# Folding an expert bias into the last row of the up-projection weight

### What is the reference?

```python
h = jnp.einsum('td,edh->teh', xf, w1) + b1      # E = 8, D = 128, H = 256
h = _ln(h, ln1_g, ln1_b)
h = jax.nn.gelu(h, approximate=False)
y = jnp.einsum('teh,ehd->ted', h, w2) + b2
out = jnp.einsum('ted,te->td', y, combine)
out = _ln(out + xf, ln_g, ln_b)
```

### What was edited?

The up-projection becomes one matmul a bank. Its left operand is `xT_one`, a ScalarE copy of the transposed tokens whose row 127 is one. In the weight, row 127 is overwritten with the bias, and the old row 127 is subtracted from rows 0 to 126 on GpSimd. The tokens leave the layer norm without gain and bias (those of layer 2's closing norm come later), so each token's 128 values sum to zero, and x[127] = -(x[0] + ... + x[126]). The old row is loaded once more, repeated over all partitions. Besides, the last `transpose1` is issued ahead of the last `down1` but one.

```diff
+        xT_one = [sb(f"xT_one{b}", [D, S]) for b in range(B)]
+        wu1_last = late(0, E1 * H1, "p (e n) -> p e n", e=E1)
...
                 if w == 0:
                     pe.wait_ge(max_done, 4 * HEADS)
-                    pe.wait_ge(ld["wu1"], 16)
-                    pe.wait_ge(bu1_ready, 16 * PARTS)
-                    pe.wait_ge(ones_ready, 1)
+                    pe.wait_ge(wu1_ready, E1)
+                    pe.wait_ge(ld["bu1"], 16)
+                    pe.wait_ge(ones_ready, B)
+                if i == 0:
+                    pe.wait_ge(xT_one_ready, b + 1)
...
-                    mm(o, xT["f1"][b][:, t * 128:(t + 1) * 128],
-                       wu1_sb[:, 2 * i:2 * i + 2, :].rearrange("p e n -> p (e n)"), start=True, stop=False)
-                    last = mm(o, ones_parts[:, 0:128], bu1_rows[:, 2 * i * H1:(2 * i + 2) * H1], start=False, stop=True)
+                    last = mm(o, xT_one[b][:, t * 128:(t + 1) * 128],
+                              wu1_sb[:, 2 * i:2 * i + 2, :].rearrange("p e n -> p (e n)"), start=True, stop=True)
...
             transpose1(1, 2)
+            transpose1(1, 3)
             down1(1, 2)
-            transpose1(1, 3)
             down1(1, 3)
...
+            def with_one(b):
+
+                act.wait_ge(xT_ready["f1"], b + 1)
+                act.wait_ge(ones_ready, B)
+                act.copy(xT_one[b][0:REST, :], xT["f1"][b][0:REST, :]).then_inc(xT_one_ready, 1)
...
+                (32, lambda: with_one(0)),
                 (32, lambda: gate_exponential(1, 0)),
...
             normalise1(0, 2)
+            with_one(1)
             gate_exponential(1, 1)
...
-            def bias_split1():
...
+            def less_last_row(e):
+
+                pool.wait_ge(ld["wu1"], 16)
+                pool.wait_ge(ld["wu1_last"], 16)
+                pool.tensor_tensor(wu1_sb[0:REST, e, :], wu1_sb[0:REST, e, :], wu1_last[0:REST, e, :], ALU.subtract)\
+                    .then_inc(wu1_ready, 1)
...
+                *[(21 + e, lambda e=e: less_last_row(e)) for e in range(E1)],
...
             sp.dma_start(wu1_sb[:, :, :], wu1).then_inc(ld["wu1"], 16)
+            sp.dma_start(wu1_last[:, :, :], wu1[REST:D].to_broadcast([D, E1, H1])).then_inc(ld["wu1_last"], 16)
             sp.dma_start(wd1_sb[:, :, :], wd1.rearrange("(t p) d -> p t d", p=128)).then_inc(ld["wd1"], 16)
             q_out(3)
             q_in(3, every, q_stacked[3])
+            sp.wait_ge(ld["wu1"], 16)
+            sp.dma_start(wu1_sb[REST:D, :, :].rearrange("p e n -> p (e n)"),
+                         bu1.rearrange("(o p) c -> o (p c)", o=1)).then_inc(ld["bu1"], 16)
```

More of the change, by code:

```diff
@@ L97, in attention_ffn_kernel @@
         wu1_sb = experts_w[:, 0:E1 * H1].rearrange("p (e n) -> p e n", e=E1)
-        bu1_sb = sb("bu1_sb", [128, E1 * H1 // 128])
         wd1_sb = experts_w[:, E1 * H1:2 * E1 * H1].rearrange("p (t d) -> p t d", t=2 * E1)
@@ L107, in attention_ffn_kernel @@
         minus_half = sb("minus_half", [128, 4])
-        ones_parts = sb("ones_parts", [PARTS, 128], BF16)
         zero = sb("zero", [128, 1])
-        bu1_part = sb("bu1_part", [128, PARTS, E1 * H1 // 128], BF16)
-        bu1_rest = sb("bu1_rest", [128, E1 * H1 // 128])
-        bu1_rows = ctxT_sb[0:PARTS].rearrange("p b k -> p (b k)").bitcast(BF16)
         k_full = [early[:, i * S2:(i + 1) * S2] for i in range(4)]
@@ L157, in attention_ffn_kernel @@
         xT["a1n"], xT["f1"] = xT["a0"], xT["f0"]
+        REST = D - 1
+        xT_one = [sb(f"xT_one{b}", [D, S]) for b in range(B)]
         r_exp = sb("r_exp", [128, QT, E0])
@@ L201, in attention_ffn_kernel @@
         ld = {n: sem(f"ld_{n}") for n in ("ctx0", "ctx1", "x", "aw0", "aw1", "col", "row", "ident", "mask_q", "mask_k",
-                                          "router", "wg0", "wu0", "wd0", "sel", "wu1", "bu1", "wd1")}
+                                          "router", "wg0", "wu0", "wd0", "sel", "wu1", "wu1_last", "bu1", "wd1")}
         consts_ready = sem("consts_ready")
@@ L215, in attention_ffn_kernel @@
         sel_ready = sem("sel_ready")
-        bu1_split = sem("bu1_split")
-        bu1_ready = sem("bu1_ready")
+        wu1_ready = sem("wu1_ready")
+        xT_one_ready = sem("xT_one_ready")
         k_proj = sem("k_proj")
@@ L1472, in _ @@
             pool.memset(minus_half[:, :], -0.5).then_inc(half_ready, 1)
-            pool.memset(ones_parts[:, :], 1.0).then_inc(ones_ready, 1)
             pool.memset(max_part[:, :, :, :], 0.0).then_inc(parts_zeroed, 1)
@@ L1480, in _ @@
             pool.wait_ge(half_ready, 2)
-            pool.wait_ge(ones_ready, 1)
             pool.wait_ge(parts_zeroed, 1)
@@ L1488, in _ @@
             pool.tensor_copy(idb[:, :], idf[:, :]).then_inc(consts_ready, 1)
+            for b in range(B):
+                pool.memset(xT_one[b][:, :], 1.0).then_inc(ones_ready, 1)
             for l in range(2):
@@ L1567, in _ @@
                 (12, lambda: k_split(3, 2)),
-                (12, lambda: bias_split1()),
                 (13, lambda: root("f0", 0)),
@@ L1658, in _ @@
             sp.dma_start(tie_f[:, :, :], ties.to_broadcast([128, E0, E0])).then_inc(ld["router"], 16)
-            sp.dma_start(bu1_sb[:, :], bu1).then_inc(ld["bu1"], 16)
             sp.dma_start(wg0_sb[:, :], wg0).then_inc(ld["wg0"], 16)
@@ L1667, in _ @@
             k_out(3)
[L1669 to L1674, removed]
             sp.wait_ge(scores_ready, HEADS)
```

### What does the profiler show before the change?

How to read it: one execution, slowest core, us unless ns; L and a number is a source line. 1 busy time by engine, 2 the same in 40 slices (tenths; PEclk the granted TensorE clock), 3 DMA queues, 4 the chain that set the end, 5 groups by cost and what they waited for, 6 DMA issues and landing times.

```text
span 283.4 us, 5162 instructions
## 1 busy us (share of the span) xinstructions
PE 241.9 (85%) x1678; PEld 142.3 (50%) x1678; DVE 199.5 (70%) x605; ACT 157.4 (56%) x222; POOL 75.3 (27%) x223
## 2 busy tenths in 40 slices
PE   2799899999868969689897789999998899898970
PEld 1564445555435547467675333444444355555770
DVE  6849956767666555897748976777787448888954
ACT  6593977667636633623233454767768535727460
POOL 4561432665221001002101340212222204523321
PEclk9999999999999997999999757999999999999997
DMA  7489799301200287000060900500000000000000
GB/s 230 152 217 232 184 202 290 95 14 45 60 0 0 58 150 131 0 0 0 3 163 6 292 6 23 144 3 1 2 0 2 1 2 1 0 0 2 21 0 19
DMA packets 18490, 19.51 MB, mean 69 GB/s; under 512 B 2008, under 2 KB 16192, under 8 KB 18120
## 3 DMA queue, kind: packets, MB, share of 16 engines
q1 hardware_dynamic: 17888, 18.25, 25.6%
q10 hardware_dynamic: 576, 0.94, 1.0%
HBM read 14.98 MB, written 4.19 MB: 68 GB/s over the span
## 4 chain that ended last, share of the span: by engine, by line
PE 63%; DVE 18%; issue 7%; ACT 7%; DMA 2%; DVEq 1%; POOL 0%; POOLq 0%; ACTq 0%; SPq 0%
PE bank L424 11%; PE bank L353 8%; PE bank L401 6%; PE bank L547 6%; PE bank L578 5%; DVE row_max L823 4%; PE bank L397 4%; PE bank L529 3%; PE bank L512 3%; PE bank L359 2%; PE bank L513 2%; PE bank L563 2%; ACT probs L1296 2%; PE bank L370 2%; PE bank L549 2%
## 5 line engine op out<-in xcount | busy, mean ns | idle before, releaser
L1296 ACT ACTIVATE probs<-bank 128x1024 f32<-128x1024 f32 x64 | 65.3, 1024 | 30.7 <-PE bank L401 25.8
L820 DVE CUSTOM_DVE_ANT_0 discard<-bank,bias_q 128x512 bf16<-128x512 f32 x64 | 42.5, 691 | 21.1 <-PE bank L353 18.9
L353 PE MATMUL bank<-k_stack,q_stack 72*128 72x512 bf16 x128 | 51.0, 401 | 5.2 <-issue 2.1
L401 PE MATMUL bank<-q_stack,k_stack 102*128 102x256 bf16 x256 | 50.6, 282 | 0.0
L823 DVE TENSOR_REDUCE row_max<-bank 128x1 f32<-128x512 f32 x64 | 41.0, 684 | 12.6 <-PE bank L353 11.9
L424 PE MATMUL bank<-probs,v_ext 128*32 128x256 f32 x512 | 35.1, 392 | 1.5 <-ACT o_sb L1303 1.1
L401 PEld LDWEIGHTS bank<-q_stack,k_stack 102*128 102x128 bf16 x256 | 25.1, 102 | 19.3 <-issue 3.4
L1510 POOL CAST max_part<-row_max 128x4 bf16<-128x4 f32 x32 | 6.2, 194 | 89.4 <-DVE row_max L823 56.3
L1281 ACT COPY q_stack<-bank 6x512 bf16<-6x512 bf16 x32 | 18.5, 578 | 20.1 <-PE bank L370 19.7
L397 PE MATMUL bank<-bias_k,idb 128*128 128x512 bf16 x64 | 24.3, 380 | 2.0 <-ACT q_stack L1281 1.0
L1378 ACT ACTIVATE early<-bank,col 128x256 f32<-128x256 f32 x32 | 15.5, 563 | 18.6 <-PE bank L563 18.6
(11 more groups left out here) (184 smaller groups left out, 385.9 us busy)
## 6 DMA issues: line engine op xcount, KB each, us to landing
k_stack<-k_bounce SPq DMA_DIRECT2D x9, 384.0 KB
q_bounce<-q_part SPq DMA_DIRECT2D x12, 192.0 KB, 2.6
q_stack<-q_bounce SPq DMA_DIRECT2D x3, 576.0 KB
k_bounce<-early SPq DMA_DIRECT2D x4, 384.0 KB, 2.6
experts_w<-in_wu SPq DMA_DIRECT2D x1, 1024.0 KB, 5.4
experts_w<-in_wg SPq DMA_DIRECT2D x1, 816.0 KB, 11.7
experts_w<-in_wu SPq DMA_DIRECT2D x1, 816.0 KB, 14.3
experts_w<-in_wd SPq DMA_DIRECT2D x1, 768.0 KB, 14.5
```

Source lines behind the costliest of these rows:

```text
L353: mm(bank[:, qt, :], q_stack[0:STACK, b, h, qt * 128:(qt + 1) * 128], k_stack[0:STACK, b, h, :], start=True, stop=True).then_inc(for_max, 1)
L401: last = mm(o, k_stack[:, b, h, kt * 128:(kt + 1) * 128], q_stack[:, b, h, :], start=(l == 1), stop=(l == 1 or kt == kts[-1]))
L820: ins = dve.tensor_tensor_reduce(discard[:, qt, :], bank[:, qt, :], bias_q[:, qt, :], 1.0, LOWEST, ALU.add, ALU.max, o)
L1296: act.activation(probs[:, n % (2 * HG), :], bank[:, at:at + 2, :].rearrange("p a n -> p (a n)"), ACT.Exp, scale=SCALE).then_inc(exp_done, 1)
```

### How fast was the old version?

| what | value |
|---|---|
| time, median of 3 runs | 284.82 us (284.71 to 290.29) |
| the profiled execution's own time | 285.48 us, span 283.4 us |
| TensorE matmul busy | 241.9 us, 85% |
| VectorE busy | 199.5 us, 70% |
| ScalarE busy | 157.4 us, 56% |
| GpSimd busy | 75.3 us, 27% |
| GpSimd addition of 128 x 256 f32 (line 1469, x4) | 769 ns each |
| ScalarE copy or activation, 128 x 512 f32 (lines 1340, 1354) | 584 and 598 ns each |
| load of the up weight, 1024 KB, issue to landing | 5.4 us |

### What did the forecast say?

TensorE was taken to set the pace in layer 2's expert stage, with VectorE close behind. From 284.8 us, 5.0 less for the bias matmuls and 1.8 more for the move gave 281.6 us, range 279.6 to 284.4.

### Faster or slower?

Faster: a run takes 1.3% less time than it did.

| kernel | median of 20 runs | lowest to highest |
|---|---|---|
| before | 287.40 us | 284.71 to 292.78 us |
| changed | 283.51 us | 281.08 to 290.19 us |

The ratio is 0.9868, with a 95% interval of 0.9837 to 0.9900: the change takes 1.3% off, 3.7 us of 284.

The account below looks back on a forecast made before the run.

Parts of the forecast that it names:

- The predicted sum: Whole kernel: 284.8 us less 5.0 for the bias matmuls plus 1.8 for the moved transposes, giving 281.6 us.
- TensorE's saving: Layer 2's eight up-projections: each falls from 2.55 to about 1.72 us, in all 6.6 us of TensorE.
- 5.0 us were expected on the path: Expert stage of layer 2: of the 6.6 us TensorE saves, 5 count on the path.
- The reason given for the rest, VectorE's load: Expert stage: VectorE, with 92% and 86% of its time taken, can't follow so large a shortening everywhere.
- The preparation: Eight GpSimd subtractions, like an addition of 0.77 us, in gaps, and two ScalarE copies under 0.6 us; both off the path.
- The move: End of expert stage: last down-projection starts at 276.8 instead of 275.00, waiting for the accumulation in one bank; costs 1.8 us.
- The feared delay of the queries by the extra 1 MB: Layer 2's attention: if it waits for the whole extra load, queued before the second batch's queries, 5.4 us more, 287.0 us.

Follow-up runs that it names:

- two more kernels with the same stretch: Fold in the old order, once with another bank for the last down-projection (ratio 0.9829), once with its preparation done twice (ratio 0.9781).
- the kernel in which TensorE had to wait 3.70 us for ScalarE: Fold in the old order, with the first 128 tokens' normalisation moved from VectorE to ScalarE in steps 3 and 5: stretch 63.44 us, ratio 0.9971.

### Why was the prediction right?

The main cause of the outcome: the change holds two parts of opposite sign. Folding the bias into the weight took 4.93 us off the time from the first up-projection of layer 2 to the end of the last VectorE instruction (62.13 us before, 57.20 with the fold alone, the transposes in their old place), because the bias matmuls were on TensorE's path: with these matmuls simply left out and nothing prepared it took 57.18. Moving the last transposes gave 2.02 us of it back (59.22 us). The predicted sum was 5.0 less 1.8, 3.2 us; this stretch gained 2.91, the whole time about 3.7. The forecast of 281.6 us started from 284.8, the median of three runs; over 20 runs the kernel before has 287.4, so the difference is what can be compared.

- **TensorE's saving was predicted at 6.6 us.** Between the start of the first and the end of the last up-projection its busy time fell from 44.80 to 38.30 us, by 6.50. An up-projection takes 1.72 us where it took 2.55: the 0.32 us of each bias matmul went, and with them the late weight load that made the second main matmul 1.05 us instead of 0.86.
- **Of this 5.0 us were expected on the path; 4.93 came.** Up to the end of the last up-projection the fold saved 5.15 us (43.44 instead of 48.59). Behind it VectorE was still at work on the step before and began the last statistics 0.85 us after that end instead of 0.03, which gave 0.22 back (13.76 us from there to the end of the last VectorE instruction instead of 13.54). That the figure came out so close is in part luck: the 5.0 was a judgement from VectorE's busy share of 92% and 86%, and no term of the sum says where the other 1.6 us would be lost.
- **The reason given for the rest, VectorE's load, was right but not all of it.** With half the columns of six steps' accumulations left out, the folded kernel gained another 0.43 us, the kernel before nothing. Most of it, 0.32 us, came behind the last up-projection, where a down-projection waits for an accumulation to free the one output bank; whether VectorE's load or the length of that accumulation counts there was not parted. In the middle of the stretch ScalarE took VectorE's place: TensorE then waited 0.57 us instead of 0.18 for its normalisation, ahead of which ScalarE has the new copy (0.40 us) and two table loads of 1.28 us each. The Trainium skill, "ScalarE: Activation LUTs", section "What ACT_TABLE_LOAD costs", gives about 1283 ns for the load of a table, whatever the set; the trace agrees with 1.28 us for the load.
- **The preparation was expected off the path, and it is.** With the extra load and the eight subtractions done twice, the time up to the end of the last VectorE instruction was 57.21 us against 57.20 with them once; with the bias matmuls left out, and without that load, the subtractions and the copies, it was 57.18. So ScalarE's second copy, which lies in this stretch, costs nothing there either; the first lies ahead of it, in a part that took 49.6 us with the fold and 50.0 before. Up to the end of the span the last two differ by 0.30 us, but all of that lies behind the last computation, where SyncE's last wait took 0.5 us with the fold and 0.2 without.
- **The move was expected to cost 1.8 us.** Alone on the kernel before it cost 1.85 (63.98 us), on top of the fold 2.02. The mechanism was the predicted one: the transposes wait for the last normalisation while TensorE stands idle for 2.40 us, and the last down-projection then waits for an accumulation, since both use one bank. Given a bank of its own in the moved order, it brought 1.61 of the 2.02 us back (57.61 us); in the old order the same bank brought 0.02.
- **The feared delay of the queries by the extra 1 MB did not come.** From the first weighted sum of layer 2's attention to the first up-projection it took 49.7 us with the change and 50.0 before; with that load doubled, 49.9.
- **What the sum left out.** The time reported is longer than the span of the records, on average by 2.27 us in the kernel before and by 1.55 in the changed one, when both were timed in turn on one chip; between the last VectorE instruction and the end of the span it is the other way, 2.26 and 2.53 us. Together these are 4.53 and 4.08, 0.45 us less, which with the 2.91 of the stretch make 3.4 of the 3.7; the rest is within the scatter ahead of the stretch. What happens outside the span no trace shows.

The version that beats both is the fold without the move: 279.79 us where the kernel before took 287.84 on the same chip, ratio 0.9691 (0.9636 to 0.9747). The 4.93 us of its stretch and about 0.45 behind it explain 5.4 us of that; the rest is scatter ahead of the stretch, and two more kernels with the same stretch came out at 0.983 and 0.978.

### What carries over to other kernels?

A bias that is added by a matmul of its own costs more than its few rows suggest: here three rows cost 0.32 us for 512 columns and 0.19 us more by the late weight load behind them. If a row of the operands is redundant (here each token's values sum to zero), the bias can ride in it, and where the preparation lies off the path it rides for nothing (57.20 us with the fold, 57.18 with no bias matmul at all). Before an instruction is put ahead of another in a fixed order, ask what fills the engine while the earlier one waits, and whether what moves back still has its output buffer free. Where whole times scatter by more than the effect, compare a stretch between two instructions that every version has, and let it end at the last computation: here it repeated to some hundredths of a us, while the end of the program alone differed by 0.3 us between kernels.

### What did the runs show of the hardware that was not expected?

- Removing a matmul of 0.32 us on the chain saved 0.41: each of the eight up-projections lost 6.50 / 8 = 0.81 us for two of them, since the weight load behind a bias matmul had begun late (1.05 us for the main matmul behind it instead of 0.86; the load itself takes 0.19).
- In the kernel in which TensorE had to wait 3.70 us for ScalarE in the middle of the expert stage, the granted clock fell there, from 1.00 (251 to 252 us) to 0.50 (253 to 256 us), and an up-projection of 1.88 us took 3.50. Its longest matmul took 1193 ns where the median is 592, the lower level of 1.2 instead of 2.4 GHz. The other kernels kept a clock of 1.00 between the first and the last up-projection.
- The time outside the span was 1.75 to 3.05 us in the kernel before and 1.48 to 1.59 in the changed one. With the bias matmuls alone left out, and the bias still loaded and split, it was 1.76 to 1.85. Part of this is only where the span ends: from the last VectorE instruction to the end of the reported time it is on average 1.81 + 2.26 = 4.07 us there and 1.55 + 2.54 = 4.09 with the fold alone. Why the kernel before has more, 4.53, is open.
